# Routing tables and the gates' sums of a fused attention and expert kernel kept in PSUM instead of SBUF

## The chip, the cores and the metric

One Trainium2 chip, eight cores, all running the same program on their own eighth of the images. The metric is the device time of the slowest core in microseconds. The kernel before takes 231.47 us, the median of three runs (231.25 to 232.17).

## The reference

The input is 64 images of 128 channels and 28x28 = 784 places, in float32. Cut to what matters:

```python
x = x + attention(_ln_c(x))        # norm over the channels
t = to_tokens(x)                   # (64, 784, 128)
t = t + experts(_ln_t(t))          # norm over a token's channels

# attention: a gate for each place, then a gate for each channel
theta, phi = relu(bn(th_w @ x)), relu(bn(ph_w @ x))   # 32 x 784
Gs = theta.T @ phi                                    # 784 x 784
ys = concat(mean(relu(bn(gxs_w @ x))), relu(bn(ggs_w @ [Gs.T, Gs])))
x = sigmoid(bn(ws2_w @ relu(bn(ws1_w @ ys)))) * x     # one gate per place
# the same again with places and channels exchanged:
x = sigmoid(W_yc) * x                                 # one gate per channel

# experts: 8 experts of 128 x 128, the best two of a token weighed
p = softmax(x @ router_w + router_b)
top_p, top_i = top_k(p, 2);  top_p /= sum(top_p)
out = sum over k of top_p[k] * (x @ expert_w[top_i[k]] + expert_b[top_i[k]])
```

## The kernel before

A core has eight images and works on them in four units (0 to 3) of two images. A unit's tokens lie in 12 tiles of 128 tokens by 128 channels; the 16 places left over from each image make a thirteenth tile, which takes part in the expert stage only in unit 3, for all units together (`tiles_in`). All engines run step lists written out in the file: SP_ORDER, POOL_ORDER, ACT_ORDER, PE_ORDER and DVE_ORDER name each step as step.number/unit, and the engine issues them in just this order. BANKS gives each use of PSUM one of eight banks of 128x512 float32. Before TensorE writes a bank it waits (`free`) for the semaphore by which the last user of that bank is done (FREED).

A unit goes through these steps. VectorE takes the statistics (stats1, moments1), GpSimd the power -0.5 (rstd1), VectorE and ScalarE normalise (norm1, norm1_high). TensorE turns the tiles (y), ScalarE copies them (y_copy), then come theta and phi (tp, tp_relu), a split in a high part (tp_high on ScalarE) and a low part (tp_low on GpSimd), turns (tt), the first product with ggs_w (mix), joint, hid, and the logit of the place gate (zs). The gate itself is a clamp on VectorE (zmin, space_clamp, L1073), an exponential on ScalarE (space_exp, L591), and 1/(1+e) on VectorE (gain, space_gain, L1080 and L1082). x1 multiplies by it. The channel stage repeats that: chan (the largest block of matmuls), gram, jc, hc, the logit cz (in columns 256 and 257 of hc's bank), clamp (L1106), exponential (L636), and cgate (channel_gate: sum L1113, reciprocal L1115, and at L1118 a copy of the gate into cg_rest, 128x128, for the left-over tile). TensorE spreads the gates over the partitions by transposes (channel_spread, cgb: L894 for the two images, L896 for the rest tile), and x1_gate (L1125) multiplies.

The second norm follows (x2_add, stats2, moments2, rstd2, bias2, norm2), turns (y2), the router's logits (logit, L915, logit_copy, and rlogit, L923, which turns them back so that tokens lie on partitions). Routing on VectorE is three steps. route1 (route_first, L1184 to L1202) takes the largest of a token's eight logits, subtracts it, picks the first expert, masks it and takes the next largest. route2 (route_second, L1206 to L1212) picks the second. gates (route_gates, L1219 to L1230) makes both weights from the exponential that ScalarE gives (router_exp, L663) and adds them into gv, a table of 8 weights per token. All tables are SBUF tiles: lg, eq, first, second, and the eight columns of mx. rlogit's bank is free after the first subtraction (rlogit_read).

For each token tile TensorE then makes the eight experts' products in two halves of 512 columns, low.i and high.i, three matmuls each (L935 to L937: high and low parts of operand and weights). ScalarE weighs the low half, three or four experts by BY_ACT (gate_low, L673), into one of six places of the ring `part`; VectorE weighs the rest and adds (gate_high, L1241); GpSimd adds the partial sums into the token (add, L494 to L502), which frees the ring for ScalarE. SP stores the tokens.

The loads at the start are queued by SP in the order of SP_ORDER. TensorE begins with 16 warm-up matmuls (L694) and five fills of four matmuls with ones (L699); each float32 one of these appears as two in the trace. A sixth fill stands in unit 2.

Of the kernel before, what the change touches and what calls it, by code (L numbers as in the profile page):

```python
# [23 lines left out]
PAIR = 2  # L24
# [29 lines left out]
CLAMP = 85.0  # L54
ADDS = LAST // 2
# [5 lines left out]
for _name, _n in (("tp_s", 1), ("tp_b", 1), ("gx_s", 1), ("gx_b", 1), ("ggs_s", 2), ("ggs_b", 2), ("ws1_s", 1),  # L61
# [52 lines left out]
load.0/0 load.1/0 load.1/1 load.0/1 small_in/0 wggs_in/0 load.1/2 load.0/2 wide_in/0 expert_in/0 load.0/3 load.1/3  # L114
# [12 lines left out]
norm1_high/0 y_copy.0.0/0 y_copy.1.0/0 y_copy.0.1/0 y_copy.1.1/0 tp_relu.0/0 tp_relu.1/0 norm1_high/1 tp_high.0/0
tp_high.1/0 gx_relu.0/0 y_copy.0.0/1 y_copy.1.0/1 y_copy.0.1/1 gx_relu.1/0 y_copy.1.1/1 joint_relu.0.0.0/0
joint_relu.0.0.1/0 joint_relu.0.1.0/0 joint_relu.0.1.1/0 tp_relu.0/1 tp_relu.1/1 joint_relu.1.0.0/0 joint_relu.1.0.1/0
joint_relu.1.1.0/0 tp_high.0/1 hid_relu.0/0 joint_relu.1.1.1/0 y_copy.0.0/2 tp_high.1/1 norm1_high/2 hid_relu.1/0  # L130
gx_relu.0/1 y_copy.1.0/2 y_copy.0.1/2 space_exp/0 y_copy.1.1/2 joint_relu.0.0.0/1 joint_relu.0.0.1/1
joint_relu.0.1.0/1 joint_relu.0.1.1/1 x1_high.0/0 joint_relu.1.0.0/1 joint_relu.1.0.1/1 x1_high.1/0 rest_high/0
gx_relu.1/1 joint_relu.1.1.0/1 joint_relu.1.1.1/1 tp_relu.0/2 hid_relu.0/1 chan_relu.0/0 hid_relu.1/1 tp_relu.1/2
chan_relu.1/0 space_exp/1 y_copy.0.0/3 gram_copy.0/0 y_copy.1.0/3 gram_copy.1/0 tp_high.0/2 gx_relu.0/2 gx_relu.1/2
jc_relu/0 x1_high.0/1 rest_high/1 chan_relu.2/0 x1_high.1/1 tp_high.1/2 hc_relu/0 joint_relu.0.0.0/2
joint_relu.0.0.1/2 joint_relu.0.1.0/2 joint_relu.0.1.1/2 channel_exp/0 joint_relu.1.0.0/2 tp_relu.0/3
joint_relu.1.0.1/2 joint_relu.1.1.0/2 joint_relu.1.1.1/2 tp_high.0/3 chan_relu.0/1 norm1_high/3 y_copy.0.1/3
y_copy.1.1/3 chan_relu.1/1 hid_relu.0/2 hid_relu.1/2 norm2_high/0 gram_copy.0/1 tp_relu.1/3 tp_high.1/3 gram_copy.1/1
space_exp/2 y2_copy.0/0 chan_relu.2/1 x_high.0/0 x1_high.0/2 y2_copy.1/0 y2_copy.2/0 x_high.1/0 y2_copy.3/0 x_high.2/0
jc_relu/1 logit_copy/0 hc_relu/1 x1_high.1/2 channel_exp/1 rest_high/2 joint_relu.0.0.0/3 x_high.3/0  # L140
joint_relu.0.0.1/3 joint_relu.0.1.0/3 gx_relu.0/3 gx_relu.1/3 joint_relu.0.1.1/3 router_exp/0 chan_relu.0/2
chan_relu.1/2 joint_relu.1.0.0/3 joint_relu.1.0.1/3 gram_copy.0/2 joint_relu.1.1.0/3 joint_relu.1.1.1/3 gate_low.0/0
# [12 lines left out]
"""
PE_ORDER = """
fill.0/0 fill.1/0 fill.2/0 fill.3/0 fill.4/0 y.0.0/0 y.1.0/0 y.0.1/0 y.1.1/0 tp.0/0 tp.1/0 tt.0/0 tt.1/0 gx/0 mix/0
y.0.0/1 y.1.0/1 y.0.1/1 y.1.1/1 tp.0/1 joint.0.0/0 joint.0.1/0 joint.1.0/0 joint.1.1/0 tp.1/1 hid.0/0 tt.0/1 tt.1/1
y.0.0/2 y.1.0/2 gx/1 mix/1 hid.1/0 centre/0 y.0.1/2 y.1.1/2 zs/0 joint.0.0/1 joint.0.1/1 joint.1.0/1 joint.1.1/1 gx/2
hid.0/1 tp.0/2 tp.1/2 chan.0/0 hid.1/1 tt.0/2 chan.1/0 zs/1 y.0.0/3 gram/0 y.1.0/3 tt.1/2 gram_turn/0 chan.2/0 jc/0  # L160
mix/2 hc/0 joint.0.0/2 joint.0.1/2 joint.1.0/2 joint.1.1/2 tp.0/3 cz/0 chan.0/1 cgb/0 chan.1/1 tt.0/3 y.0.1/3 y.1.1/3
hid.0/2 hid.1/2 tp.1/3 gram/1 zs/2 chan.2/1 tt.1/3 gram_turn/1 y2.0/0 y2.1/0 y2.2/0 y2.3/0 jc/1 mix/3 logit/0 gx/3
hc/1 joint.0.0/3 joint.0.1/3 cz/1 low.0/0 rlogit/0 chan.0/2 cgb/1 chan.1/2 joint.1.0/3 joint.1.1/3 gram/2 low.1/0
high.0/0 low.2/0 gram_turn/2 hid.0/3 hid.1/3 jc/2 low.3/0 high.1/0 zs/3 low.4/0 y2.0/1 y2.1/1 y2.2/1 chan.2/2 y2.3/1
low.5/0 high.2/0 high.3/0 logit/1 hc/2 high.4/0 cz/2 low.6/0 low.7/0 high.5/0 cgb/2 rlogit/1 high.6/0 low.8/0 chan.0/3
# [74 lines left out]
def metaformer_kernel(nc, a, out, out_rest):  # L240
    with ExitStack() as ctx:
# [1112 lines left out]
```

## Time and profile before

| what | value |
|---|---|
| median of 3 runs | 231.47 us |
| the profiled execution | 231.87 us |
| span of its slowest core | 230.1 us, core 6 |
| spans of all cores | 227.3 to 230.1 us |
| TensorE, matmul | 212.7 us busy, 92% |
| VectorE | 174.4 us, 76%, 576 instructions |
| ScalarE | 167.4 us, 73%, 437 instructions |
| GpSimd | 141.7 us, 62%, 128 instructions |

The shares of busy time are means over stages in which different engines set the pace, so they must be read by stretch of time. The ends of matmuls are modelled: two of them overlap in the record, and a short wait between them doesn't show.

### The profile page before, as it was taken

What the parts mean: (1) busy time and instruction counts of PE and PEld (TensorE: products, weight loads), DVE (VectorE), ACT (ScalarE), POOL (GpSimd) and SP (SyncE); (2) the same over time, 40 slices, a digit from 0 to 9 for tenths busy, and PEclk for the clock granted to TensorE, in tenths of its full rate; (3) what the DMA queues carried; (4) which work ended last, traced back from release to release, by engine and by line L of the source; (5) the groups of instructions that cost most, each with busy time, mean ns of one, the idle gap of its engine ahead of it and who ended that gap; (6) DMA issues with size and microseconds to landing.
All of it is one profiled execution on the core that took longest, in us unless ns stands there. A gap on an engine that the chain in (4) does not pass through costs nothing. (4 is left out here: it accounts for less than half of the span.)

```text
span 230.1 us, 4871 instructions; the slowest of 8 cores (227.3 to 230.1 us)
## 1 busy us (share of the span) xinstructions
PE 212.7 (92%) x1600; PEld 167.4 (73%) x1600; DVE 174.4 (76%) x576; ACT 167.4 (73%) x437; POOL 141.7 (62%) x128
## 2 busy tenths in 40 slices
PE   8869999999998999999999999999989799998980
PEld 8845665678986987869968779997656576676860
DVE  2776599953281394647957879999999999999992
ACT  2079999697398867869599684287989995936760
POOL 4441659764047033093333599387977999799996
PEclk9979999999999999999999999999999999999996
DMA  6999900000000000000000010001101011110121
GB/s 146 296 283 342 329 17 1 0 3 3 0 3 0 0 4 0 3 1 4 0 0 4 0 46 3 0 0 50 47 0 46 3 46 47 47 46 2 46 90 59
DMA packets 3864, 11.60 MB, mean 50 GB/s; under 512 B 432, under 2 KB 560, under 8 KB 3600
## 3 DMA queue, kind: packets, MB, share of 16 engines
q1 hardware_dynamic: 3840, 11.30, 15.2%
q8 instruction: 13, 0.21, 0.4%
q14 instruction: 11, 0.09, 0.1%
HBM read 8.08 MB, written 3.21 MB: 49 GB/s over the span
## 5 line engine op out<-in xcount | busy, mean ns | idle before, releaser
L673 ACT ACTIVATE part<-bank,gv 128x128 f32<-128x128 f32 x175 | 48.2, 385 | 13.1 <-PE bank L937 6.0
L1241 DVE SCALAR_TENSOR_TENSOR part<-bank,gv,part 128x128 f32<-128x128 f32 x196 | 53.6, 339 | 0.7 <-PE bank L937 0.6
L935 PE MATMUL bank<-weh,xh 128*128 128x512 f32 x98 | 41.4, 423 | 3.2 <-DVE part L1241 3.1
L937 PE MATMUL bank<-weh,xl 128*128 128x512 f32 x98 | 38.4, 392 | 0.0
L936 PE MATMUL bank<-wel,xh 128*128 128x512 f32 x98 | 38.4, 391 | 0.0
L494 POOL TENSOR_TENSOR part<-part 128x512 f32<-128x512 f32 (+1 forms) x25 | 31.7, 1268 | 7.7 <-DVE part L1241 7.5
L511 ACT ACTIVATE j<-bank,small 32x384 f32<-32x384 f32 (+5 forms) x48 | 30.4, 674 | 0.8 <-PE bank L786 0.4
L829 PE MATMUL bank<-x1h,wch 128*128 128x256 f32 (+1 forms) x120 | 30.2, 288 | 0.0
L830 PE MATMUL bank<-x1h,wcl 128*128 128x256 f32 (+1 forms) x120 | 29.3, 281 | 0.0
L935 PEld LDWEIGHTS bank<-weh,xh 128*128 128x128 f32 x98 | 18.4, 188 | 11.6 <-issue 6.7
L470 POOL TENSOR_TENSOR x1l<-tok,x1h 128x768 fp32r<-128x768 f32 x8 | 14.9, 1866 | 14.9 <-ACT x1h L597 14.9
L829 PEld LDWEIGHTS bank<-x1h,wch 128*128 128x128 f32 (+1 forms) x120 | 21.6, 180 | 0.7 <-issue 0.6
L830 PEld LDWEIGHTS bank<-x1h,wcl 128*128 128x128 f32 (+1 forms) x120 | 21.6, 180 | 0.1
L937 PEld LDWEIGHTS bank<-weh,xl 128*128 128x128 f32 x98 | 18.4, 188 | 4.1
L511 ACT ACTIVATE chan<-bank,small 128x256 f32<-128x256 f32 (+1 forms) x20 | 10.4, 561 | 14.4 <-PE bank L841 14.4
L936 PEld LDWEIGHTS bank<-wel,xh 128*128 128x128 f32 x98 | 18.5, 189 | 2.4
L465 POOL TENSOR_TENSOR tp_l<-tp_l_f,tp_h 128x384 fp32r<-128x384 f32 (+1 forms) x8 | 9.6, 1215 | 16.0 <-ACT tp_h L553 16.0
L449 POOL TENSOR_TENSOR rstd<-var,mhalf 128x12 f32<-128x12 f32 (+1 forms) x4 | 9.3, 2318 | 16.2 <-DVE var L1020 12.7
L484 POOL TENSOR_TENSOR xl<-xl_f,xh 128x384 fp32r<-128x384 f32 (+1 forms) x16 | 17.2, 1081 | 2.4 <-ACT xh L653 2.4
L517 ACT ACTIVATE tok<-x_in,shift,rstd 128x128 f32<-128x128 f32 x28 | 11.2, 494 | 9.4 <-DVE shift L1040 9.4
L835 PE MATMUL bank<-x1l,wch 128*128 128x256 f32 (+1 forms) x120 | 17.4, 281 | 0.0
L441 POOL TENSOR_TENSOR rstd<-var,mhalf 128x13 f32<-128x13 f32 (+2 forms) x5 | 10.2, 2030 | 11.2 <-DVE var L1020 8.5
(162 smaller groups left out, 482.5 us busy)
## 6 DMA issues: line engine op xcount, KB each, us to landing
out<-tok SPq DMA_DIRECT2D x12, 256.0 KB, 2.1
x_in<-in_x SPq DMA_DIRECT2D x4, 448.0 KB, 10.8
wcl_f<-in_wide SPq DMA_DIRECT2D x1, 1764.0 KB, 18.8
x_in<-in_x SPq DMA_DIRECT2D x4, 384.0 KB, 11.5
wggs<-in_wggs SPq DMA_DIRECT2D x1, 1200.5 KB, 13.5
wel_f<-in_expert SPq DMA_DIRECT2D x1, 512.0 KB, 19.6
xl_f<-in_expert_b SPq DMA_DIRECT2D x1, 512.0 KB, 21.0
small<-in_small SPq DMA_DIRECT2D x1, 356.5 KB, 9.6
```

The lines of the kernel that those rows point to most:

```text
L470: nc.gpsimd.tensor_tensor(x1l[:, whole(h), :], tok[u][:, whole(h), :], x1h[:, whole(h), :].bitcast(F32), ALU.subtract).then_inc(sem("x1_lo ...
L484: nc.gpsimd.tensor_tensor(xl[o][:, span(f, u)], y2_ch[o][:, span(f, u)], xh[o][:, span(f, u)].bitcast(F32), ALU.subtract).then_inc(sem("xl ...
L494: nc.gpsimd.tensor_tensor(own[:, :, 0:2, :], own[:, :, 0:2, :], own[:, :, 2:4, :], ALU.add)\
L511: return nc.scalar.activation(dst, src, ACT.Relu, bias=b, scale=s)
L673: last = nc.scalar.activation(part[:, place, e, :], bank(f"low{i}", u)[:, e * C:(e + 1) * C], ACT.Copy, scale=gv[u % 2][:, i, e:e + 1])
L829: nc.tensor.matmul(dst, wch[:, j, lo:hi], both(x1h, j), start=(j == 0), stop=False)
L830: nc.tensor.matmul(dst, wcl[:, j, lo:hi], both(x1h, j), start=False, stop=False)
L835: nc.tensor.matmul(dst, wch[:, j, lo:hi], both(x1l, j), start=False, stop=False)
L935: nc.tensor.matmul(dst, xh[o][:, own], weh[:, half], start=True, stop=False)
L936: nc.tensor.matmul(dst, xh[o][:, own], wel[:, half], start=False, stop=False)
L937: return nc.tensor.matmul(dst, xl[o][:, own], weh[:, half], start=False, stop=True)
L1241: return nc.vector.scalar_tensor_tensor(out=sums[:, place, :], in0=src, scalar=weight[:, e:e + 1], in1=onto, op0=ALU.mult, op1=ALU.add)
```

## The change

First, the tables of routing move into rlogit's bank. The turned logits fill 8 of every 32 columns there; the other 24 now hold the tables: table 0 is gap (in place of the logits), table 1 is eq, table 2 is weighed, and in gates the first three columns of table 0 hold the total and both weights. `first` and `second` stay in SBUF, in 16 cells per token (GRID) instead of 13, ordered by block (cell). So unit 3 handles 16 cells in one operation where it had 12 and 1 in two. rlogit's bank is free only when the gates are done (gatev_ready). Second, the exponentials of both gates and the sums 1+e move into unused columns of zs's and hc's banks, which are now free after the reciprocal. Third, the copy of the channel gate into cg_rest goes from VectorE (L1118) to ScalarE, as a step of its own (cg_rest), and channel_spread waits for it. Fourth, all five order lists and BANKS are new; fill.3 stands between y.1.0/0 and y.0.1/0, fill.4 in the product stage of unit 1, and small_in is the third load.

```diff
-FREED = {... "zs": ("szlogit_ready", 1), ... "hc": ("czlogit_ready", 1), ... "rlogit": ("rlogit_read", 1)}
+FREED = {... "zs": ("gain_ready", 2), ... "hc": ("cgate_ready", 2), ... "rlogit": ("gatev_ready", 1)}
...
-load.0/0 load.1/0 load.1/1 load.0/1 small_in/0 wggs_in/0 load.1/2 load.0/2 wide_in/0 expert_in/0 load.0/3 load.1/3
+load.0/0 load.1/0 small_in/0 load.1/1 load.0/1 wggs_in/0 load.0/2 load.1/2 wide_in/0 load.1/3 expert_in/0 load.0/3
...
+        def cells(u):
+            return 4 * blocks(u)
+        def cell(i):
+            return GRID - 1 if i == LAST else 4 * (i % 3) + i // 3
+        def table(k, u):
+            every = bank("rlogit", u)[:, 0:T * blocks(u)].rearrange("p (n s e) -> p n s e", s=4, e=E)
+            return every[:, :, k, :]
...
-                nc.scalar.activation(se[:, :], sz[:, :], ACT.Exp).then_inc(sem("sexp_ready"), 1)
+                nc.scalar.activation(bank("zs", u)[:, SEXP], sz[:, :], ACT.Exp).then_inc(sem("sexp_ready"), 1)
...
+            def cg_rest_copy(u):
+                need(act, "cgate_ready", u, 2)
+                need(act, "cgb_filled", u - 1, 1)
+                by_row = cg[:, :].unsqueeze(1).unsqueeze(3).to_broadcast([C, T // REST, PAIR, LEFT])
+                nc.scalar.copy(cg_rest[:, :, :, :], by_row).then_inc(sem("cg_rest_ready"), 1)
...
-                nc.vector.tensor_scalar(sg[:, :], se[:, :], 1.0, None, ALU.add).then_inc(sem("gain_ready"), 1)
+                nc.vector.tensor_scalar(zs[:, SONE], zs[:, SEXP], 1.0, None, ALU.add).then_inc(sem("gain_ready"), 1)
...
-                nc.vector.tensor_scalar(mx[:, 5, 0:n], mx[:, 3, 0:n], 1.0, None, ALU.add).then_inc(sem("gate_step"), 1)
+                nc.vector.tensor_scalar(total, exp, 1.0, None, ALU.add).then_inc(sem("gate_step"), 1)
...
-                nc.vector.tensor_tensor(of(gv[u % 2], u), of(first, u), of(second, u), ALU.add).then_inc(sem("gatev_ready"), 1)
+                nc.vector.tensor_tensor(gv[u % 2][:, 0:n, :], weighed, second[:, 0:n, :], ALU.add)\
+                    .then_inc(sem("gatev_ready"), 1)
```

In the lists, for the steps that the prediction speaks of (each unit after the slash):

```
PE   before: y.0.1/1 y.1.1/1 tp.0/1 joint.0.0/0 ... joint.1.1/0 tp.1/1 hid.0/0
PE   after:  y.0.1/1 y.1.1/1 joint.0.0/0 ... joint.1.1/0 tp.0/1 tp.1/1 hid.0/0
PE   after:  hc/3 low.1/1 cz/3 high.0/1 high.1/1 high.2/1 cgb/3
ACT  before: tp_relu.0/0 tp_relu.1/0 norm1_high/1 tp_high.0/0 tp_high.1/0
ACT  after:  tp_relu.0/0 tp_relu.1/0 tp_high.0/0 tp_high.1/0 norm1_high/1
ACT  after:  channel_exp/3 gate_low.1/1 cg_rest/3
DVE  before: gate_high.5/2 route1/3 route2/3 gate_high.6/2 ... gate_high.9/2 gates/3 gate_high.10/2 gate_high.11/2
DVE  after:  gate_high.5/2 route1/3 gate_high.6/2 route2/3 gate_high.7/2 ... gate_high.10/2 gates/3 gate_high.11/2
POOL before: add.2/2 add.3/2 x_low.2/3 add.4/2 x_low.3/3 add.5/2
POOL after:  add.2/2 x_low.0/3 x_low.1/3 x_low.2/3 add.3/2 add.4/2 x_low.3/3 add.5/2
```

## Rows read from the trace of the kernel before

**Rows 1.** the cores view: span and mean granted clock of a core
```profile
core 5: 227.3 us, clock 0.996
core 6: 230.1 us, clock 0.984
```

**Rows 2.** busy us of PE, PEld, DVE, ACT, POOL by stretch; clock, DMA, GB/s
```profile
30.00:140.00 110.00, 108.32 (x972) 87.37 (x969) 72.60 (x195) 88.45 (x201) 54.36 (x36) 1.00 0.01 4
140.00:208.00 68.00, 63.24 (x353) 48.43 (x351) 65.79 (x224) 49.62 (x159) 55.78 (x54) 1.00 0.08 28
208.00:229.00 21.00, 15.34 (x66) 12.23 (x66) 17.74 (x68) 11.52 (x43) 18.99 (x21) 0.93 0.13 51
```

**Rows 3.** the chain that ended last, in order: start us, us, what
```profile
195.05 0.17 DVE mx L1184
...
209.88 1.31 POOL part L494
```

**Rows 4.** TensorE's waits, 140 to 210 us: us in total, times, longest
```profile
PE bank L935 <- DVE part L1241: 3.1, 5, 1.2
PE bank L904 <- ACT x_in L525: 0.8, 1, 0.8
PE bank L923 <- ACT logit L659: 0.7, 1, 0.7
PE bank L896 <- DVE cg_rest L1118: 0.2, 1, 0.2
```

**Rows 5.** VectorE's groups by form: shapes, count, busy us, mean ns of one, idle
```profile
L1219 DVE TENSOR_SCALAR mx<-mx 128x12 f32<-128x12 f32 x3 | 2.4, 796 | 0.0
...
L1080 DVE TENSOR_SCALAR sg<-se 128x13 f32<-128x13 f32 x4 | 2.0, 509 | 1.7 <-ACT se L591 1.7
...
L1230 DVE TENSOR_TENSOR gv<-first,second 128x96 f32<-128x96 f32 x3 | 1.7, 582 | 0.1
L1118 DVE COPY cg_rest<-cg 128x128 f32<-128x128 f32 x4 | 1.7, 430 | 0.1
...
L1230 DVE TENSOR_TENSOR gv<-first,second 128x104 f32<-128x104 f32 x1 | 1.2, 1220 | 0.0
...
L1189 DVE TENSOR_TENSOR lg<-bank,mx 128x96 f32<-128x96 f32 x4 | 1.0, 255 | 0.1
...
L1199 DVE SCALAR_TENSOR_TENSOR lg<-first,lg 128x96 f32<-128x96 f32 x3 | 0.8, 257 | 0.1
...
L1219 DVE TENSOR_SCALAR mx<-mx 128x13 f32<-128x13 f32 x1 | 0.2, 166 | 0.0
```

**Rows 6.** timelines of VectorE and GpSimd: start us, us, engine, line, operation
```profile
152.60 1.24 DVE L1219 TENSOR_SCALAR mx<-mx 128x12 f32<-128x12 f32 x1
...
152.52 1.29 POOL L494 TENSOR_TENSOR part<-part 128x512 f32<-128x512 f32 x1
...
206.51 1.22 DVE L1230 TENSOR_TENSOR gv<-first,second 128x104 f32<-128x104 f32 x1
```

**Rows 7.** the timeline of TensorE and ScalarE, 203 to 217 us
```profile
203.10 1.05 PE L699 MATMUL bank<-ones 128*128 128x128 f32 x8
...
210.38 0.39 PE L935 MATMUL bank<-weh,xh 128*128 128x512 f32 x1
...
211.07 0.39 PE L935 MATMUL bank<-weh,xh 128*128 128x512 f32 x1
...
212.85 3.73 ACT L673 ACTIVATE part<-bank,gv 128x128 f32<-128x128 f32 x14 [0.73 <-POOL tok L500]
```

**Rows 8.** TensorE at the start: timeline; a stretch with busy us and granted clock
```profile
6.20 4.63 PE L699 MATMUL bank<-ones 128*128 128x128 f32 x40
12.19 0.88 PE L728 MATMUL bank<-small,tok 128*128 128x128 f32 x6 [1.36 <-DMA small<-in_small]
14.22 0.33 PE L726 MATMUL bank<-small,tok 128*128 128x128 f32 x1 [1.16 <-ACT tok L517]
...
15.00:16.00 1.00, 1.00 (x7) 0.50 1.00 233
```

More of the change, by code:

```diff
@@ L125 @@
+x_low.1/3 x_low.2/3 add.3/2 add.4/2 x_low.3/3 add.5/2 add.0/3 add.1/3 add.2/3 add.3/3 add.4/3 add.5/3 add.6/3
 """
 ACT_ORDER = """
[L127 to L130, printed above, removed]
@@ L155 @@
+gate_low.10/3 gate_low.11/3 gate_low.12/3
 """
 PE_ORDER = """
[L157 to L165, printed above, removed]
@@ new lines @@
+gram_turn/2 chan.2/2 jc/2 hid.0/3 hid.1/3 hc/2 low.1/0 zs/3 high.1/0 y2.0/1 y2.1/1 y2.2/1 y2.3/1 low.2/0 high.2/0 cz/2
+high.3/0 low.3/0 low.4/0 low.5/0 high.4/0 high.5/0 chan.0/3 cgb/2 chan.1/3 low.6/0 logit/1 low.7/0 low.8/0 high.6/0
+gram/3 rlogit/1 chan.2/3 gram_turn/3 low.9/0 high.7/0 high.8/0 low.10/0 high.9/0 high.10/0 low.11/0 low.0/1 jc/3
+high.11/0 hc/3 low.1/1 cz/3 high.0/1 high.1/1 high.2/1 cgb/3 high.3/1 y2.0/2 y2.1/2 low.2/1 low.3/1 low.4/1 y2.2/2
+y2.3/2 low.5/1 low.6/1 logit/2 low.7/1 fill.4/0 high.4/1 low.8/1 high.5/1 rlogit/2 high.6/1 low.9/1 high.7/1 high.8/1
@@ L186 @@
[L186 to L190 removed]
+stats1.0/0 moments1.0/0 stats1.1/0 bias1.0/0 moments1.1/0 norm1/0 bias1.1/0 scales/0 stats1.2/1 moments1.2/1
@@ new lines @@
+x1_rest/2 mix_high/3 mix_low/3 czmin/1 rest_low/2 cgate/1 x1_gate.0/1 x1_gate.1/1 x2_add_high/1 route1/0 stats2.2/1
+route2/0 gates/0 moments2.2/1 bias2.2/1 gate_high.0/0 norm2/1 zmin/3 gain/3 x1.0/3 x1.1/3 gate_high.1/0 czmin/2
+gate_high.2/0 x1_rest/3 cgate/2 rest_low/3 gate_high.3/0 gate_high.4/0 x1_gate.0/2 x1_gate.1/2 gate_high.5/0
+x2_add_high/2 stats2.2/2 moments2.2/2 gate_high.6/0 route1/1 bias2.2/2 route2/1 gate_high.7/0 gates/1 gate_high.8/0
+gate_high.9/0 gate_high.10/0 gate_high.11/0 czmin/3 cgate/3 gate_high.0/1 gate_high.1/1 x1_gate.0/3 x1_gate.1/3
@@ L1193, in route_first @@
+                gap, eq, one = table(0, u), table(1, u), first[:, 0:n, :]
+                nc.vector.tensor_reduce(mx[:, 0, 0:n], gap, AX_X, ALU.max).then_inc(sem("route"), 1)
+                need(dve, "route", u, 1)
+                nc.vector.tensor_tensor(gap, gap, tiles(0, u), ALU.subtract).then_inc(sem("route"), 1)
+                need(dve, "route", u, 2)
+                nc.vector.scalar_tensor_tensor(out=eq, in0=gap, scalar=0.0, in1=rank(u), op0=ALU.is_equal,
                                                op1=ALU.mult).then_inc(sem("route"), 1)
-                need(dve, "route", u, 2)
@@ L1218, in route_gates @@
+                exp, spare, weighed = mx[:, 0, 0:n], table(0, u), table(2, u)
+                total, g1, g2 = (spare[:, :, k] for k in range(3))
                 need(dve, "rexp_ready", u, 1)
-                nc.vector.tensor_scalar(mx[:, 5, 0:n], mx[:, 3, 0:n], 1.0, None, ALU.add).then_inc(sem("gate_step"), 1)
+                need(dve, "route", u, 10)
+                nc.vector.tensor_scalar(total, exp, 1.0, None, ALU.add).then_inc(sem("gate_step"), 1)
                 need(dve, "gate_step", u, 1)
-                nc.vector.reciprocal(mx[:, 6, 0:n], mx[:, 5, 0:n]).then_inc(sem("gate_step"), 1)
+                nc.vector.reciprocal(g1, total).then_inc(sem("gate_step"), 1)
@@ L1236, in gate_high @@
                 need(dve, "low_gated", u, i + 1)
-                sums, weight = part[:, turn(i, u) % RING, :, :], gv[u % 2][:, i, :]
+                sums, weight = part[:, turn(i, u) % RING, :, :], gv[u % 2][:, cell(i), :]
                 def weigh(e, place, onto):
```

250 lines of the change are left out of this document (123 added, 127 removed).

## The prediction

> **What bounds the kernel now.** I read the cores first. Core 6 is the slowest at 230.1 us, core 5 lies at 227.3 [rows 1]. The profiled execution took 231.87 us, so 1.8 us lie around the span, and it stands 0.4 us above the median of the three runs, 231.47. The sum below is made against 231.87 and then carried over to the median by taking off 0.4.
>
> Next the busy time by stretch [rows 2]. From 30 to 140 us TensorE is busy for 108.3 of 110 us and VectorE for 72.6: TensorE sets the pace, and what VectorE or ScalarE save there is hidden. From 140 to 208 us VectorE is busy for 65.8 of 68 us, TensorE for 63.2, GpSimd for 55.8, ScalarE for 49.6: VectorE is the tightest, TensorE is close behind. From 208 us on the chain is a tail: seven token sums of GpSimd follow one another almost without a gap from 209.88 us on [rows 3], beside 17.7 us of VectorE [rows 2]. So a saving must fall in the second stretch or in the start, and it ends where TensorE has no more waits to give.
>
> How many it has, the waits of TensorE show [rows 4]: between 140 and 210 us it waits 3.1 us for banks that VectorE's weighing (L1241) hasn't freed, 0.2 us for VectorE's copy of the rest gate, 0.8 and 0.7 us for ScalarE. Together 4.8 us. That is a ceiling for what a faster VectorE can bring in this stretch, whatever it saves itself.
>
> **The routing in PSUM.** Two kinds of rows show why VectorE is slow there. Subtracting from a bank (L1189) takes 255 ns for 128x96 and never longer; the same work among SBUF tiles has the same price when nothing disturbs it (L1199, 257 ns) but the means of L1219 and L1230 are 796 and 582 ns over three units, and 1220 ns for L1230 in unit 3, where L1219 alone costs 166 ns undisturbed [rows 5]. The long ones end with an operation of GpSimd: L1219 runs from 152.60 to 153.84 us, and GpSimd's L494 from 152.52 to 153.81 [rows 6]. VectorE stands still until GpSimd's operation is over. The weighing L1241, which also reads a bank, shows none of this, and L1185, L1189 don't either.
>
> In the new code each of the 17 routing operations of a unit has one operand in the rlogit bank (the tables gap, eq and weighed, the sums total, g1, g2), and none reads two SBUF tensors. The Trainium skill, "GPSIMD Engine Reference", in its table of the engine's facts, says that its SBUF interfaces are shared with VectorE, with contention for two-port modes or two SBUF inputs; by that rule all these waits go, and the rows agree.
>
> Saving in VectorE's own time. L1219: 3 x (796 - 166) = 1.9 us. L1230: 3 x (582 - 257) + (1220 - 257) = 1.9 [rows 5]. Seven more lines (L1226, L1212, L1208, L1223, L1192, L1197, L1206) repeat the pattern in the same view and hold 4.7 us between them. Two small operations of unit 3 go as well (0.2). Sum 8.7 us for four units, 3.4 of them in unit 3 and 2.5 in unit 2. The sums of the two gates' exponentials: L1080 is 4 x (509 - 166) = 1.4 us [rows 5], and L1113, of the same pattern, 0.7. The copy of the rest row, L1118, leaves VectorE: 4 x 430 ns = 1.7 us [rows 5]. Together 12.5 us of 174 us of VectorE.
>
> What of it lies where VectorE is tight? Unit 1's routing (1.9), unit 2's (2.5), unit 3's (3.4), and the channel gate of unit 3 (1.0): 8.8 us between 140 and 208 us. The rest (3.7) lies under TensorE and brings nothing. 8.8 us meet the ceiling of 4.8 us. I take TensorE's wait for L1241 whole (3.1, as the last long one, 1.2 us, follows unit 3's gates), the 0.2 for the rest row, and 0.3 of the 1.5 us that it waits for ScalarE, which itself waits for the gates. That gives **-3.6 us**. Bounds: 0 (another wait steps in) and -7 (TensorE's modelled ends hide short waits, so the ceiling may be some 2 us higher).
>
> **What an operation on PSUM costs.** A write of VectorE or ScalarE into a bank isn't in this trace; a read is, at 255 against 257 ns [rows 5]. Bounds for the write: -0.05 us (a hint at best, the destination being the only thing changed) and +0.13 us each, at which 68 operations would give 8.7 us back. I take 0, by the nearest row, the read. The Trainium skill, "VectorE: DVE Perf Modes", section on the TRN2 errata, gives 58 cycles of fixed cost from SBUF and 120 from PSUM. By that an operation would be 65 ns dearer, some 4 us for all (an estimate from that page). The rows on reads speak against it.
>
> **The rest row on ScalarE.** ScalarE gets four copies of 128x128; 0.27 us apart when packed (14 weighings of that size in 3.73 us [rows 7]); with the wait ahead of a copy and its way out, say 0.4, 1.6 us in all. ScalarE has 18 us idle between 140 and 208 us. Behind each copy stands what follows it in ScalarE's list (a copy of y or a weighing), and for it waits the transpose of channel_spread on TensorE, and for that x1_gate on VectorE. In units 0 to 2 chan.0 or chan.1 of a later unit stands between cz and cgb on TensorE, several us of cover. In unit 3 the cover is three halves, 3 x 0.69 = 2.1 us (two starts 0.69 us apart [rows 7]), against clamp 0.16, exponential 0.2, gate 0.35, one weighing of four quarters 1.1 and the copy 0.4, some 2.2. The exposed part is about what TensorE waits there now. I take 0; without the cover it is +1.1.
>
> **Longer holds of banks.** rlogit's bank is freed by gatev_ready instead of rlogit_read, zs's and hc's by the gate instead of the clamp. rlogit/3 lies in bank 7, whose next user, high.2/3, comes 16 halves later on TensorE: 16 x 0.69 = 11 us. rlogit/2 (bank 0) has 14 halves and two turns. Now the way from unit 3's first reduce, at 195.05 us [rows 3], to the end of its gates, at 207.7 [rows 6], is 12.7 us; with 3.4 us less it is 9.3. Covered, if the saving comes. zs/0 has y.1.0/2 and three joints as cover, about 2 us, against 1.2 us for clamp, exponential and reciprocal. 0, bounds 0 and +1.9.
>
> **The start and the lists.** "small" is now asked for third, so the first transposes don't wait for it (1.36 us [rows 8]); but y.0.1/0 still waits for ScalarE's normalising, so that is no gain by itself. ScalarE makes tp_high/0 before norm1_high/1, and TensorE runs the joints of unit 0 before tp.0/1. Worked through, norm1_high/1 ends near 23.5 us instead of 21.8, the four turns follow, joints start near 24.4 instead of 25.8 us, with 0.9 us of tp.0/1 now behind them: **-0.5 us**, bounds +1 and -1.5. Two of five fills before the first transposes are moved, fill.3 into a gap, fill.4 into unit 1's products. A fill costs TensorE 1.05 us [rows 7]; in the late stretch it has some waits to take it: **+0.3**, bounds 0 and +1.05. GpSimd's list takes unit 3's x_low ahead of one or two of unit 2's sums: unit 3's operands come sooner, and ScalarE, which waits for those sums in its ring of six places, later; VectorE's list puts one weighing between route1 and route2, or none, and keeps gates behind. I take 0 for both, bounds 1.3 us (one x_low) each way.
>
> **Sum.** -3.6 - 0.5 + 0.3 = -3.8 us: 228.1 against the profiled time, **227.7** against the median. Own range 225.7 to 229.7.
>
> **The rivals.** (A) All of it lands: the new lists turn the 8.8 us of VectorE into time, TensorE's hidden waits go too: -7, 224.5 us. For it: VectorE is busy for 97% of the stretch. Against: TensorE's 93%. 0.12. (B) Nothing in the end: the wait moves. GpSimd, with 55.8 of 68 us and no part in the saving, makes ScalarE wait for its ring of partial sums, or operations on PSUM cost 0.1 us more each: 231.0 us. 0.19. (C) Slower: the held banks. If the route stays at 12 us because writes into a bank are dear, high.2/3 waits 12.7 - 11 = 1.7 us and low.2/2 about 1.9, nothing is won and the fill costs 1: 231.5 + 3.6 + 1 - 0.5, near 235.5; half of it gives 233.5. It decides from a hold of 11 us on. 0.09. (D) The clock at the start. Core 6 ran its turns and theta/phi at half clock (0.50, the lower level) after waits of 1.36 and 1.16 us [rows 8], and it is the core that sets the time, 2.8 us behind core 5 [rows 1]. Five fills took it 4.63 us; with three its first gap starts near 9.0 and ends at 11.1, 2.1 us, the second is 1.3: 3.4 us idle against 2.5. If the low level lasts into the mixing (56 matmuls, 2.5 us at full clock) the core loses 5 us more than now: 233. 0.06. (E) The change doesn't do what it says: VectorE's long operations stay, since the SBUF operand alone is enough to hold it. The rows of L1241 exclude this nearly; it counts under B.
>
> **How the numbers follow.** Forecast 0.54, A 0.12, B 0.19, C and D 0.15. Faster by over 0.5% (what a measurement of this kernel can tell from none) means under 230.3 us: forecast, A and a little of B, 0.69. Within: 0.16. Slower, over 232.6: 0.15. The range reaches to A below and over B above, 224.6 to 232.4, and leaves out some 0.2.
>
> **What the profile would show.** L1219 near 170 ns, L1230, L1226 and L1212 near 260 in all units, also beside GpSimd. VectorE's busy time near 162 us. TensorE's waits for L1241 under 1 us between 140 and 208. The first sum of the tail near 206 instead of 209.9 us, the tail as long as now, 18 us. Wrong if a wait of TensorE for the gates (a bank held), a longer wait of ScalarE for GpSimd's sums, or the clock at 0.5 on more cores before 20 us shows.

## The result, and the profile after

The changed kernel takes 232.41 us (median of 22 runs, 231.1 to 234.48), the kernel before 231.6 in the 22 runs beside them: a ratio of 1.0046, interval 1.0026 to 1.0066. That is slightly slower, but less than the 0.5% that the prediction calls a difference; it is 4.7 us above the forecast and just outside the stated range (224.6 to 232.4). Single executions of some kernels below, with the cores of one die at a lower granted clock (0.80 to 0.93), take some 10% longer: the ratios leave them out, the medians don't. The profiled execution took 233.56 us, the third longest of the 22, so its slowest core shows the loss larger than it is on the median.

The cores view of the changed kernel, which answers to [rows 1]:

```profile
core 0: 228.3 us, clock 0.982
...
core 2: 231.8 us, clock 0.981
...
core 7: 226.5 us, clock 0.987
```

Before, seven cores lay between 227.3 and 228.0 us and one at 230.1. Now they spread over 5.3 us, all at a lower clock than before's undisturbed cores, and the best is faster than any of before. The time is that of the worst. The kernel before isn't free of this either: in its 27 executions beside e13 to e16 one core in four had a span of 229.2 us or more, where the rest lie near 228.

The stretches of core 2 (columns as in [rows 2]):

```profile
30.00:140.00 110.00, 105.41 (x935) 86.16 (x934) 70.64 (x177) 83.81 (x187) 45.42 (x29) 0.97 0.01 2
140.00:208.00 68.00, 67.29 (x388) 52.98 (x388) 63.78 (x235) 54.66 (x177) 61.77 (x60) 1.00 0.08 28
208.00:231.80 23.80, 16.59 (x72) 13.03 (x70) 18.32 (x70) 11.77 (x43) 20.86 (x23) 0.95 0.16 59
```

The late stretch did what was hoped for: TensorE busy for 67.29 of 68 us, where it was 63.24. The loss is in the first row: TensorE stood for 4.6 us where it stood for 1.7, and the granted clock fell to 0.97. TensorE's waits on the same core over the whole span, cut (columns as in [rows 4]):

```profile
PE bank L753 <- DVE tok L1072: 6.1, 3, 3.2
...
PE bank L960 <- DVE part L1265: 0.7, 2, 0.4
```

The second row is all that is left between 140 and 210 us of the 4.8 us of [rows 4]. The first is new: the turns of the normalised tile wait for VectorE's normalising (L1072, L1047 before), near 11, 22 and 41 us, the last the longest. VectorE's groups by form on core 2 (columns as in [rows 5]):

```profile
L1072 DVE TENSOR_SCALAR tok<-x_in,rstd,shift 128x128 f32<-128x128 f32 x24 | 13.2, 617 | 0.1
...
L1126 DVE TENSOR_TENSOR xr<-xm,xr 32x256 fp32r<-32x256 f32 x4 | 6.3, 1564 | 5.8 <-ACT xr L621 5.8
...
L1209 DVE TENSOR_TENSOR bank<-bank,mx 128x96 f32<-128x96 f32 x3 | 0.8, 266 | 0.1
...
L1253 DVE TENSOR_TENSOR gv<-bank,second 128x96 f32<-128x96 f32 x3 | 0.8, 257 | 0.1
...
L1106 DVE TENSOR_SCALAR bank<-bank 128x13 f32<-128x13 f32 x4 | 0.7, 179 | 3.1 <-ACT bank L609 3.1
...
L1242 DVE TENSOR_SCALAR bank<-mx 128x12 f32<-128x12 f32 x3 | 0.5, 169 | 1.1 <-ACT mx L688 1.1
```

L1242 is the old L1219 (796 to 169 ns), L1253 the old L1230 (582 to 257), L1106 the old L1080 (509 to 179), L1209 the old L1189, which now also writes a bank (255 to 266). The two groups on top are the other side. In the same view of the kernel before they read:

```profile
L1047 DVE TENSOR_SCALAR tok<-x_in,rstd,shift 128x128 f32<-128x128 f32 x24 | 6.5, 340 | 0.1
...
L1100 DVE TENSOR_TENSOR xr<-xm,xr 32x256 fp32r<-32x256 f32 x4 | 3.1, 778 | 3.3 <-ACT xr L603 3.2
```

So the same 24 normalisings cost 6.7 us more, and four mixings of the rest rows 3.2 more. That is why VectorE's busy time is 173.4 us and not 162.

Where most of the 6.7 us come from, the timelines of core 0 show (start us, us, engine, line, operation, idle before it), VectorE, GpSimd and TensorE in turn:

```profile
33.62 6.45 DVE L1072 TENSOR_SCALAR tok<-x_in,rstd,shift 128x128 f32<-128x128 f32 x6
...
31.09 5.29 POOL L475 TENSOR_TENSOR wcl<-wcl_f,wch 128x588 fp32r<-128x588 f32 x3
36.61 2.00 POOL L483 TENSOR_TENSOR tp_l<-tp_l_f,tp_h 128x384 fp32r<-128x384 f32 x2 [0.23 <-ACT tp_h L571]
38.56 4.74 POOL L475 TENSOR_TENSOR wcl<-wcl_f,wch 128x588 fp32r<-128x588 f32 x3
...
40.13 0.55 PE L753 MATMUL bank<-small,tok 128*128 128x128 f32 x3 [1.80 <-DVE tok L1072]
```

The same six operations on core 0 of the kernel before, when GpSimd had nothing to do (its next operation, wcl, starts at 29.33 us):

```profile
26.26 1.63 DVE L1047 TENSOR_SCALAR tok<-x_in,rstd,shift 128x128 f32<-128x128 f32 x6
```

The new VectorE list puts norm1/2 behind wide_high, and wide_high is what GpSimd's wide_low (L475) waits for. So the six operations, each over SBUF tiles alone, now lie beside GpSimd's long ones: 6.45 us instead of 1.63.

Last, the granted clock on TensorE's windows view of core 2 (stretch; us, busy us and instructions; clock; DMA share, GB/s):

```profile
38.00:40.00 2.00, 0.29 (x3) 1.00 0.00 0
40.00:42.00 2.00, 0.53 (x5) 0.97 0.00 0
42.00:44.00 2.00, 2.00 (x12) 0.50 0.00 0
...
48.00:50.00 2.00, 2.00 (x19) 0.82 0.00 0
```

After 4 us with 0.8 us of work TensorE runs at the lower level (1.2 GHz) from just before 42 to 48.7 us: 6.8 us at half speed, 3.4 us lost. Cores 2 to 5 show this; cores 0 and 1 show 3.4 us at the lower level there (on core 0 the clock is 0.66 and 0.50 in the rows from 42 and 44 us), after 2 us with 0.33 us of work on core 0. Cores 6 and 7 escape it and have their 3.4 us near 23 us, after a wait of the first turns, and core 5 has another 3.4 us from 11 us on. In the profiled execution of before only core 6 had such a stretch ahead of the tail.

How much the front lost and the rest gained is read from the last product (its first matmul's start, the second number of "first and last start"). First core 0 of the kernel before:

```profile
L935 PE MATMUL bank<-weh,xh x98: 387/397/500, 100.0 to 220.0; 128*128 128x512 f32 x98
```

Then cores 0 and 2 of the changed kernel:

```profile
L960 PE MATMUL bank<-weh,xh x98: 393/398/505, 116.2 to 220.2; 128*128 128x512 f32 x98
...
L960 PE MATMUL bank<-weh,xh x98: 391/398/506, 119.8 to 223.7; 128*128 128x512 f32 x98
```

Core 0 ends its products where it ended them before, although it lost 1.7 us by the clock and 1.8 by the wait at 38 to 42 us: without both it would be at about 216.5 (worked out, not run). Core 2 lost 3.4 by the clock and some 3.2 by the wait, and is at 223.7. Behind the last product come 8.1 us on both, where it was 7.5.

There is a loss ahead of both, in the first 30 us. Core 0 again: the windows view, the first joint on TensorE, and VectorE's normalising of unit 1, each first before and then after:

```profile
0.00:30.00 30.00, 27.31 (x227) 20.81 (x228) 19.87 (x96) 19.86 (x40) 13.23 (x20) 1.00 0.87 270
0.00:30.00 30.00, 24.64 (x211) 18.84 (x211) 20.61 (x89) 17.69 (x36) 13.48 (x19) 1.00 0.91 270
...
23.76 0.45 PE L786 MATMUL bank<-tp_h,mix_h 64*128 64x384 f32 x2
24.10 0.45 PE L811 MATMUL bank<-tp_h,mix_h 64*128 64x384 f32 x2
...
18.24 1.62 DVE L1047 TENSOR_SCALAR tok<-x_in,rstd,shift 128x128 f32<-128x128 f32 x6
20.06 2.30 DVE L1072 TENSOR_SCALAR tok<-x_in,rstd,shift 128x128 f32<-128x128 f32 x6
```

TensorE stands for 5.4 us of the first 30 where it stood for 2.7; over the eight cores the mean is 5.5 against 3.3. One fill of 1.05 us left this stretch, so by 30 us the changed kernel has some 1.2 us less of its work done, and the joints start later although tp.0/1 now stands behind them. Unit 1's normalising begins 1.8 us later, behind statistics that start at 12.52 instead of 10.62 us and wait 0.95 us for their load, which now stands behind small_in; and it takes 2.30 us, as GpSimd's tp_low (19.00 to 21.01 us) runs beside it. The four turns wait 1.5 us for it. That the load order is the first cause is read from the trace; no run puts the loads back.

### The profile page after: what moved, and what is told of

Same layout as the page of the kernel before. It is cut to its first block and busy times, and to the rows that moved or that the text cites. A ratio compares the mean times of both kernels' runs of the same rounds, so it can differ in the third digit from the quotient of the medians.

```text
span 231.8 us, 4875 instructions; the slowest of 8 cores (226.5 to 231.8 us)
## 1 busy us (share of the span) xinstructions
PE 213.6 (92%) x1600; PEld 170.6 (74%) x1600; DVE 173.4 (75%) x570; ACT 167.9 (72%) x441; POOL 141.5 (61%) x128
## 5 line engine op out<-in xcount | busy, mean ns | idle before, releaser
L698 ACT ACTIVATE part<-bank,gv 128x128 f32<-128x128 f32 x175 | 48.8, 387 | 13.9 <-PE bank L962 7.2
L488 POOL TENSOR_TENSOR x1l<-tok,x1h 128x768 fp32r<-128x768 f32 x8 | 15.9, 2000 | 25.3 <-ACT x1h L615 25.3
L459 POOL TENSOR_TENSOR rstd<-var,mhalf 128x13 f32<-128x13 f32 (+2 forms) x5 | 12.4, 2478 | 20.3 <-DVE var L1045 15.7
L483 POOL TENSOR_TENSOR tp_l<-tp_l_f,tp_h 128x384 fp32r<-128x384 f32 (+1 forms) x8 | 8.1, 1030 | 14.4 <-ACT tp_h L571 14.4
L502 POOL TENSOR_TENSOR xl<-xl_f,xh 128x384 fp32r<-128x384 f32 (+1 forms) x16 | 16.4, 1038 | 0.0
## 6 DMA issues: line engine op xcount, KB each, us to landing
x_in<-in_x SPq DMA_DIRECT2D x4, 384.0 KB, 12.1
```

Source lines behind the costliest of these rows:

```text
L488: nc.gpsimd.tensor_tensor(x1l[:, whole(h), :], tok[u][:, whole(h), :], x1h[:, whole(h), :].bitcast(F32), ALU.subtract).then_inc(sem("x1_lo ...
L502: nc.gpsimd.tensor_tensor(xl[o][:, span(f, u)], y2_ch[o][:, span(f, u)], xh[o][:, span(f, u)].bitcast(F32), ALU.subtract).then_inc(sem("xl ...
L698: last = nc.scalar.activation(part[:, place, e, :], bank(f"low{i}", u)[:, e * C:(e + 1) * C], ACT.Copy, scale=gv[u % 2][:, cell(i), e:e + 1])
```

## The experiments

The theory: the routing brought what was forecast, and the new start gave it back, by VectorE standing beside GpSimd's wide_low, TensorE waiting, and the clock falling after the wait. Rivals: GpSimd's chain or the held banks took the gain. The kernels of a group ran on one chip beside the kernel before; e1 to e4, e5 to e8, e9 to e12 and e13 to e16 are such groups, with medians of before of 231.75, 232.04, 231.94 and 232.06 us. Each ratio is to before in the same group, with its 95% interval.

**The loss made in the kernel before.** e4: VectorE's list of before, norm1/2 behind wide_high.

```diff
-bias1.2/2 norm1/2 wide_high.0/0 tp_tok.0/1 tp_tok.1/1 wide_high.1/0 expert_shift/0 stats1.2/3
+wide_high.0/0 wide_high.1/0 tp_tok.0/1 tp_tok.1/1 bias1.2/2 expert_shift/0 norm1/2 stats1.2/3
```

> The kernel before, with one edit: bias1.2/2 and norm1/2 run behind both wide_high steps, tp_tok/1 and expert_shift, as in the changed list. Theory S: norm1/2 runs beside GpSimd's wide_low and takes 4 to 6 us, TensorE waits for it (y.0.0/2 stands ahead of gx/1 and mix/1 here), and the clock falls on most cores: 3 to 7 us slower than before, 234.5 to 238.5. Theories G and P: 231.5 to 232.5.

Measured: 238.96 us, 1.0308 (1.0258 to 1.0359). TensorE's waits, then its windows, core 1:

```profile
PE bank L728 <- DVE tok L1047: 5.9, 1, 5.9
```
```profile
34.00:36.00 2.00, 0.00 (x0) 0.89 0.00 0
36.00:38.00 2.00, 1.45 (x6) 0.50 0.03 8
...
42.00:44.00 2.00, 2.00 (x33) 0.91 0.00 0
```

One moved group of steps, 7 us: wait and clock appear together, on all eight cores (a low stretch from 32 to 35 us on). That a late norm1/2 costs wait and clock is shown in a kernel that has nothing else of the change. How much of the changed kernel's loss it is, this run doesn't say: TensorE's list of before asks for the turn earlier.

**The loss taken out of the changed kernel.** e1: norm1/2 ahead of wide_high.

```diff
-moments1.2/2 wide_high.0/0 wide_high.1/0 tp_tok.0/1 tp_tok.1/1 bias1.2/2 expert_shift/0 norm1/2 mix_high/1
+moments1.2/2 bias1.2/2 norm1/2 tp_tok.0/1 tp_tok.1/1 wide_high.0/0 wide_high.1/0 expert_shift/0 mix_high/1
```

> The changed kernel, with one edit: VectorE's list runs bias1.2/2 and norm1/2 ahead of tp_tok/1 and both wide_high steps, and not beside GpSimd's wide_low. Theory S (the start costs it: norm1/2 takes 6.4 us instead of 1.6 beside GpSimd's wide_low, TensorE waits 1.8 us or more for it near 38 us, and the clock then falls to its lower level for 3.4 or 6.8 us): norm1/2 back to 1.6 us, no stretch at half clock near 42 us, slowest core 2 to 4 us shorter, 228.5 to 230.5 us. Theory G (GpSimd sets the end from 174 us on and the start doesn't matter): 232.4 within 0.5. Theory P (dear writes or held banks in the routing): 232.4 as well.

Measured: 232.12 us, 1.0032 (1.0002 to 1.0062), a miss. The wait for L1072 is down to 1.4 us and the spread over cores to 1.7 us (227.6 to 229.3), but wide_high and so wide_low come later, and TensorE now waits for GpSimd's next step, x1_low (core 3):

```profile
PE bank L860 <- POOL x1l L488: 1.9, 3, 1.3
PE bank L753 <- DVE tok L1072: 1.4, 2, 1.0
```

Cores 1 to 5 still show 3.4 us at the lower level near 41 us. So taking norm1/2 out of GpSimd's way did not win the time back; the loss moved.

e9 takes before's order of both steps over (norm1_high/1 ahead of tp_high/0 on ScalarE as well); e13 puts the two mixing copies ahead of stats1.2/2 in addition.

```diff
-bias1.2/1 norm1/1 mix_high/0 mix_low/0 stats1.2/2 moments1.2/2 wide_high.0/0 wide_high.1/0 tp_tok.0/1 tp_tok.1/1 bias1.2/2 ... norm1/2
+bias1.2/1 norm1/1 stats1.2/2 mix_high/0 moments1.2/2 mix_low/0 bias1.2/2 norm1/2 wide_high.0/0 tp_tok.0/1 tp_tok.1/1 wide_high.1/0 ...
```

> The changed kernel with the first 40 us of two lists as they were before: ScalarE makes norm1_high/1 ahead of tp_high/0, and VectorE runs stats1.2/2 straight after norm1/1 and bias1.2/2, norm1/2 ahead of wide_high.0, then tp_tok/1, wide_high.1. Theory S: norm1/1 and norm1/2 take 1.6 us each again, TensorE's waits for L1072 (2.4 to 6.1 us) go, no half clock at 22 or 42 us; slowest core 227 to 228.5, time 228.5 to 230. If it only shifts the wait to x1_low, as in e1: 231 to 232.5.

> e9 with VectorE's mix_high/0 and mix_low/0 ahead of stats1.2/2, as in the changed list, so that TensorE doesn't wait 1.7 us for mix_l near 23 us. Theory S: the low clock near 26 us goes, slowest core 0.5 to 1.5 us shorter than in e9 (231.8): 230.3 to 231.3. If norm1/2 then comes late enough to make TensorE wait near 38 us again: 231.8 or more.

Measured: e9 231.84 us, 0.9998 (0.9977 to 1.0019), a miss of the 228.5 to 230 of the theory; e13 231.82 us, 0.998 (0.9956 to 1.0005), a miss as well. Two cores of e9, cut:

```profile
core 0: 225.9 us, clock 0.990
core 1: 230.1 us, clock 0.975
```

Core 0, without a stretch at the lower level, needs 225.9 us, 1.4 us under the best core of before; the seven others have one or more near 25 and 43 us. So with these orders an undisturbed core is about 1.4 us faster than in the kernel before (one core of one execution), and a core that loses its clock sets the time. Core 0 also has a new wait, 1.4 us for mix_low, which e13 moves to others (1.7 us for x1_low, 1.4 for the turns). Both keep the changed kernel's order of loads: TensorE stands for 5.3 to 6.7 us of e9's first 30, where it stood for 2.4 to 4.2 before.

**Work in the wait.** e2: two fills (matmuls on ones, 8 each) ahead of the turn that waits; nothing of the wait's cause is changed.

```diff
-centre/0 y.0.0/2 zs/0
+centre/0 fill.4/0 fill.5/0 y.0.0/2 zs/0
```

> The changed kernel with two more fills (16 matmuls with ones, some 1.9 us) on TensorE between centre/0 and y.0.0/2, where it waits for norm1/2. The wait for VectorE stays; only TensorE's idleness goes. If the clock is the larger part of the loss at the start: no half clock near 42 us on most cores, 230 to 231 us. If the wait itself is: 232.4 and more (up to +0.5 for the fills).

Measured: 230.60 us, 0.9986 (0.995 to 1.0022), no difference from before; 1.8 us under the changed kernel by the medians, 1.4 by the ratios (0.9986 against 1.0046). TensorE on core 0:

```profile
38.00:40.00 2.00, 1.94 (x18) 1.00 0.00 0
40.00:42.00 2.00, 1.85 (x18) 1.00 0.00 0
...
44.00:46.00 2.00, 2.00 (x19) 1.00 0.03 8
```

No core falls near 42 us any more (one does at 11, one at 24 us), and the spans lie at 226.9 to 228.6. This is the clock's part of the loss apart from the wait's: 1.4 to 1.8 us.

More fills, in other gaps of the start: e8 has five more than the changed kernel, e10 is e9 with three, e14 is e13 with four (one ahead of each of y.0.0/0 and y.0.0/1, two ahead of y.0.0/2).

> The changed kernel with five more fills, each in a wait of TensorE in the first 40 us: one ahead of y.0.0/0, one ahead of y.0.1/0, one ahead of y.0.0/1, two ahead of y.0.0/2. If the clock after waits at the start is what is left there: no stretch at half clock before 220 us on nearly all cores, spans within 1 us of each other near 226.5 to 228, time 228.5 to 229.8. If the clock is no more than half of it: as e2, 230.6.

> e9 with three more fills in waits: two ahead of y.0.0/0 (five there, as before) and one more ahead of y.0.1/0. If what is left in e9 is the clock after the first waits (11 to 18 us): 0.5 to 1.5 us shorter than e9, 227.5 to 229. Otherwise equal to e9.

> e13 with four more fills at the waits of TensorE in the first 40 us (one ahead of y.0.0/0, one ahead of y.0.0/1, two ahead of y.0.0/2). Theory S, the clock part: no half clock before 220 us on most cores, 228.5 to 230, faster than both kernels by 1%. If the fills cost as much as the clock: as e13 or e2, 230.6 to 231.5.

Measured: e8 231.33, 0.9975 (0.9953 to 0.9997); e10 231.71, 0.999 (0.9969 to 1.0012); e14 230.69 (7 runs), 0.9932 (0.9899 to 0.9964). e10 kept its low stretches, from 25 to 27 us on (four cores) and from 41 to 44 us on (all eight): its fills stood at the start and not in the gap. e8 has only one core with such a stretch, at 230.1 us, and the others lie at 227.7 to 228.5: the fills cost what the clock gives. e14 is faster than both kernels, by some 0.7% and 1%; core 4 alone had a low stretch (230.3 us), the rest 227.7 to 229.2. But its 230.69 us are no less than e2's 230.60, though by the ratios, each to before in its own group, it is 0.5% lower; whether the orders of e13 add to e2's two fills stays unclear. The gain isn't one of a shorter path: over all its executions the median span of a core is 228.0 us against 228.2 for before, that of the slowest core 228.9 against 230.2. Fewer cores lose the clock. e8's 231.33 misses the 228.5 to 229.8 hoped for.

e15 asks what a fill is worth in before, whose core 6 had such a stretch: one fill between y.1.0/0 and y.0.1/0.

> The kernel before with one more fill between y.1.0/0 and y.0.1/0, where its TensorE waits for ScalarE. If the clock after that wait (14.5 us, on one core of the profiled run) sets the slowest core: 229.5 to 231, 0.5 to 1% faster than before. If not: 231.5 to 232.

Measured: 231.18, 0.997 (0.9942 to 0.9997), no low stretch on any core of the profiled execution ahead of the tail, all between 228.0 and 229.2 us, where seven of before lay at 227.3 to 228.0. So one fill mends the slow core of [rows 1] there, and the cores pay some 0.8 us for it; in its other executions up to 231.7 us still occur, so it isn't a cure.

**The routing in PSUM, undone alone.** e3: the three tables in SBUF tiles, all else (banks' holds, lists) as in the changed kernel. e11: e3 with rlogit's bank free after the first read.

```diff
-            every = bank("rlogit", u)[:, 0:T * blocks(u)].rearrange("p (n s e) -> p n s e", s=4, e=E)
-            return every[:, :, k, :]
+            return held[k][:, 0:cells(u), :]
```

> The changed kernel, all lists and holds as they are, but the three routing tables gap, eq and weighed (with the sums in them) lie in SBUF tiles again. If VectorE's saving in the routing is real and still counts: routing operations of 0.5 to 1.2 us come back, 8 us of VectorE, and the time rises by 1.5 to 4 us, to 234 to 236. If GpSimd is the bound at the end and VectorE has slack: under 1 us, 232.4 to 233.4. If operations on PSUM are dear: faster than 232.4.

> e3 (tables in SBUF, 242.2 us) with rlogit's bank free again after the first subtraction. If e3's 10 us are VectorE's waits beside GpSimd: still 240 to 242.5. If they are the held bank together with the slow route: back to 233 to 236.

Measured: e3 242.16, 1.0442 (1.0391 to 1.0494); e11 241.51, 1.0426 (1.0373 to 1.0479). Beside each other: of the hold no effect is seen (the intervals are 0.5% wide to each side), and VectorE beside GpSimd costs some 10 us, two to seven times what I had expected. VectorE by form, then TensorE's waits, e3, core 7:

```profile
L1219 DVE SCALAR_TENSOR_TENSOR held<-first,held 128x96 f32<-128x96 f32 x3 | 2.5, 846 | 0.1
```
```profile
PE bank L960 <- DVE part L1266: 6.5, 5, 1.9
...
PE bank L960 <- DVE gv L1254: 3.2, 2, 1.8
```

The same work that takes 257 to 266 ns with an operand in the bank. The 10 us aren't VectorE's time alone: four of the eight cores also have 3.4 us at the lower level from 186 to 188 us on, which no core of the changed kernel has.

**The code on the lists of before.** e5: the change's code, before's lists, with cg_rest put into ScalarE's and banks exchanged for the longer holds. e12: e5 with cg_rest/1 later and cgate/1 ahead of route1/0. e16: of the change only the gates' exponentials and sums in PSUM and the rest row on ScalarE, before's routing and lists.

> The code of the change (tables and sums in PSUM, longer holds, rest row copied by ScalarE) on the five lists of the kernel before; only cg_rest steps are put in ScalarE's list and some uses of banks exchanged, so that no held bank is asked for early. If my first account of VectorE holds (5.9 us of waits off the late chain, 4.8 us of TensorE's waits as the ceiling): 227 to 229 us, and VectorE's busy time 162 us. If GpSimd takes over at once: 229.5 to 231. If the holds or the copy on ScalarE cost what the tables bring: 231.5 or more.

> e5 (the change's code on the lists of before, 245.8 us) with my placing mended: cg_rest/1 four steps later in ScalarE's list, where it doesn't hold up the relus of unit 3, and cgate/1 ahead of route1/0. If e5's loss was that placing (TensorE waited 4.1 us for ScalarE and the clock fell at 104 us): 234 to 238. What remains above 231.5 is the price of the held banks on lists not made for them (waits for gv of 2.2 and 2.6 us). If the holds cost nothing in themselves: 227 to 230.

> The kernel before with one part of the change: the exponentials and sums of both gates in PSUM (zs's and hc's banks held longer) and the rest row copied by ScalarE; routing as before, in SBUF. Four of VectorE's 12.5 us go, 1 of them late. If that part is harmless: 230.5 to 231.8. If the copy on ScalarE and the holds cost on lists not made for them: 232.5 to 235. e12, with the routing in PSUM as well, stands at 241.9.

Measured: e5 245.83, 1.057 (1.0535 to 1.0604), in part probably by where cg_rest/1 stood (TensorE waits 4.1 us for a joint's copy behind it); e12 241.86, 1.0439 (1.0384 to 1.0494); e16 232.78, 1.0038 (1.0017 to 1.006). TensorE's waits in e12, core 1:

```profile
PE bank L897 <- DVE gv L1190: 2.6, 1, 2.6
PE bank L812 <- DVE gv L1190: 2.2, 1, 2.2
```

Two waits for gv, that is for a held rlogit bank: rival C's mechanism, with 4.8 us together, and behind it the lower clock, from 153 to 157 us on (four cores) and from 185 to 191 us on (all eight). Code and lists belong together. In e16 the weighing wait stays (3.5 us), as it should, and a joint waits 0.8 us for ScalarE, which has the added copies.

**GpSimd's chain.** From 177.75 us on, the chain of waits of core 2 runs through GpSimd almost without a gap, cut:

```profile
206.86 0.75 POOL tok L516
...
208.42 1.25 POOL part L512
```

e6 is e2 with one of GpSimd's two token additions of each group of four left out (14 operations, so a partial sum is missing from the output). e7 is e2 with more of the groups of three.

```diff
-BY_ACT = ("343443", "444444", "334434", "3443333")
+BY_ACT = ("343443", "434343", "333433", "3433333")
```

> The changed kernel with two fills in the wait (as in e2), and one thing left out: of the pairs that ScalarE weighs in fours, GpSimd's second addition into the token (L518, 0.74 us each, 14 of them, 10 of them after 140 us); their tokens lack one partial sum. If GpSimd is the bound from 174 us on, as the chain says: 3 to 7 us shorter than e2 (230.6), 224 to 227.5. If VectorE or TensorE stand just behind it: 1 to 2 us, 229. If GpSimd only looks critical: 230.6.

> The changed kernel with two fills in the wait (as in e2), and BY_ACT with six pairs changed from 4 to 3 in units 1 to 3: GpSimd loses 6 additions (0.8 us each, 4.9 us), ScalarE 12 weighings, VectorE gains 12 (0.27 us each, 3.2 us). GpSimd as the bound: 1 to 3 us shorter than e2, 228 to 229.5. VectorE as close a bound: equal to e2 or up to 2 us longer, 230.6 to 232.5.

Measured: e6 230.41, 0.992 (0.99 to 0.9941), against e2's 230.60 and 0.9986 (0.995 to 1.0022) in its own group; e7 231.84, 0.998 (0.995 to 1.001). 14 operations of about 0.74 us, some 10 us of GpSimd's time, move the time by 0.2 us by the medians and 1.5 by the ratios, less than the 3 to 7 us expected if GpSimd were the bound. Where it falls, the last product and the span show (start of its first matmul; e2's core 0, then e6's):

```profile
219.59 0.39 PE L960 MATMUL bank<-weh,xh 128*128 128x512 f32 x1
core 0: 227.6 us, clock 0.993
221.79 0.39 PE L958 MATMUL bank<-weh,xh 128*128 128x512 f32 x1
core 0: 228.4 us, clock 0.993
```

The last product comes no sooner in e6 (219.8 to 222.0 us over the cores, 218.9 to 220.6 in e2), but behind it come 6.6 us instead of 8.0, on every core. So GpSimd doesn't set the pace up to the last product, where TensorE is busy for 67.3 of 68 us; it does set part of the tail behind it, 1.4 us here.

## Why the prediction was wrong, by its steps

- **The routing in PSUM, -3.6 us: right for TensorE's waits, but it never became time.** The 19 lines of the routing fall from 26.1 to 17.7 us of VectorE (8.7 forecast), the two gates' sums from 3.4 to 1.4, the rest row's 1.7 go: 12.1 us against 12.5. TensorE's waits between 140 and 210 us fall from 4.8 to 0.7, so 4.1 us went, and its busy time from 140 to 208 us rose to 67.3 us. No run turned that into time: the nearest is e9's core 0, 1.4 us under the best core of before. Taken away again under the new lists, the tables in PSUM cost 10 us (e3, e11); those lists were made for a quick routing, so that isn't what the change brought. The Trainium skill, "GPSIMD Engine Reference", in its table of the engine's facts, has contention on the shared SBUF interface for two SBUF inputs or two-port modes. The runs agree that there is contention, in both directions: 796 to 169 ns with the operand in PSUM, 1.63 to 6.45 us for six operations put beside wide_low; which mode these operations ran in, no row shows.
- **PSUM's price, 0: right within 10 ns.** Reading a bank and writing SBUF takes 257 ns (L1253), reading and writing the bank 266 (L1209): at 9 ns each the 68 operations cost 0.6 us. The Trainium skill, "VectorE: DVE Perf Modes", section on the TRN2 errata, has 58 cycles of fixed cost from SBUF and 120 from PSUM, 65 ns more by an estimate from that page. Measured are 0 ns for the read (257 against 257) and 9 for the write, and the measurement decides.
- **The rest row, 0, and the longer holds, 0: right here.** No wait of TensorE on either in the changed kernel. e16 shows that on before's lists this half of the change has no gain of its own (1.0038); e12 shows what the holds cost on lists not made for them.
- **"VectorE's busy time near 162 us": wrong.** 173.4. I subtracted what left and didn't look for what the new order puts beside GpSimd: 6.7 us of normalising, 3.2 of mixing.
- **"The start and the lists, -0.5 us, bounds +1 and -1.5": the step that failed.** It failed twice. First, units 0 and 1, the part that I worked through: I set a start of the joints near 24.4 us against 25.8, and 25.8 is core 6's, which ran its turns at half clock (25.77). On core 0 they start at 23.76 before and at 24.10 after, with tp.0/1 now behind them. So the 24.4 was met and the gain wasn't there: by 30 us the changed kernel is some 1.2 us behind on the mean of the cores, not 0.5 ahead. I gave small_in's earlier load no price and didn't see that it puts off unit 1's. Second, unit 2's normalising I passed over, though both lists were in the diff and I had just named the contention. VectorE's list puts norm1/2 and wide_high in the other order; with wide_low's 6.4 us beside it this is the very pattern of [rows 6]. Its measured size in this kernel: 1.8 to 3.2 us of wait and 1.7 to 3.4 of clock on six cores. On core 0 the terms add up within 1 us: 2.7 + 1.8 + 1.7 lost up to 50 us, 0.9 and 4.2 won from 50 to 140 and from 140 to 208.
- **Rival D: the right mechanism in the wrong place.** I looked for it before 20 us on one core and gave it 0.06 at 233. It came near 42 us on six cores and near 23 on two; before 20 us it came on one core (core 5, from 11 us on), as before (core 6, from 14). Its price a time, 1.7 us a stretch, was smaller than the 5 I had; that it hits some core nearly always, and that the slowest of eight counts, made it decisive. That its 233 us is the nearest of all to the 232.41 measured is luck: it reckoned with one stretch at three times the price and with no loss by waits.
- **Fills, +0.3:** not measured apart from the rest; at the start e15 shows some 0.8 us for one on the cores that didn't need it.

What stays open: why e9 and e10 still lose the clock on most cores near 25 and 43 us, when e9's core 0, with waits of 1.4 us or less, doesn't. The runs show that e14's fills end most of it, not which of the waits starts it on one core and not on another. Open too is what the changed kernel would take with before's order of loads and fills; e9 and e13, which put back parts of two lists, are 0.6 us under it by the medians, 1.1 and 1.5 by the ratios, and no faster than before.

## What to carry to other kernels

When operations are slow because another engine's run beside them, and a change cures some and reorders the rest, lay the new order of both engines side by side over the whole kernel: a step with SBUF operands alone that now falls beside the other engine's long ones can take several times its time (here 1.4 to 4.7 times). Compare like cores: a moment read on a core at the lower clock is no base for a forecast. Here a wait of TensorE of 2 to 4 us cost 1.7 to 3.4 us again through the clock, on some cores, and the slowest core is the time; so read all cores, and put idle matmuls into a wait that stays, there and not elsewhere. An engine on the chain of waits isn't thereby the bound of the whole chain: take some of its work out and look which stretch gets shorter.

## What the runs showed that I had not expected

- Ahead of the tail the lower clock came in stretches of 3.4 or 6.8 us here, and the same program gets one or two of them, at different times, on different cores: 226.5 to 231.8 us for equal work.
- VectorE's six normalisings beside GpSimd took 6.45 us on core 0 and 7.64 on core 2, four to five times the 1.63 alone.
- Two fills of 1.05 us each, all in vain as work, make the changed kernel 1.4 to 1.8 us faster (e2); e14, with four and before's order at the start, takes 230.69 us, 0.9932 of before (0.9899 to 0.9964).
- GpSimd is the chain of waits for its last 50 us, and when 10 us of its work go, the last product comes no sooner and only the tail behind it gets 1.4 us shorter (e6).
